# Linear attention with a mixture of experts on one core: the attention stage rebuilt to work one 128-token chunk at a time

**Profiler page.** The page is one execution under the profiler, slowest core; times in us unless marked ns, Lnnn a source line. Parts: engine busy times, 40 slices in busy tenths (PEclk is TensorE's granted clock), DMA queues, the critical chain, the costliest instruction groups (busy, mean ns, idle before and its releaser), DMA issues.

```text
span 903.8 us, 22156 instructions
## 1 busy us (share of the span) xinstructions
PE 793.8 (88%) x6822; PEld 693.4 (77%) x6822; DVE 538.1 (60%) x1646; ACT 469.7 (52%) x1195; POOL 479.1 (53%) x564
## 2 busy tenths in 40 slices
PE   2765789999999999999799999999999999999600
PEld 1543578788888887788599989999999999999600
DVE  6885987767777777677434444444444444443276
ACT  4786657667676776665244444444444444444200
POOL 2230267777766677600555656666666666665500
PEclk9898899999999999999899999999999999999955
DMA  5899144444444455543067677788877777777199
GB/s 171 253 271 245 66 141 120 119 120 114 123 115 135 123 135 126 125 125 139 22 207 244 216 244 240 241 245 239 247 237 246 242 242 241 242 237 228 43 385 356
DMA packets 124403, 171.99 MB, mean 190 GB/s; under 512 B 13376, under 2 KB 91088, under 8 KB 124368
## 3 DMA queue, kind: packets, MB, share of 16 engines
q1 hardware_dynamic: 110736, 142.47, 52.9%
q0 software_dynamic: 13632, 29.09, 9.9%
HBM read 125.67 MB, written 41.65 MB: 185 GB/s over the span
## 4 chain that ended last, share of the span: by engine, by line
PE 77%; DVE 9%; DMA 8%; issue 2%; ACT 1%; DVEq 1%; SPq 1%; POOL 0%; POOLq 0%; ACTq 0%
PE bank L662 21%; PE bank L651 20%; PE bank L544 15%; PE bank L532 5%; PE bank L601 4%; DMA big<-y_rows 3%; PE bank L610 3%; PE bank L641 3%; PE bank L597 2%; DMA seq<-kept 2%; PE bank L553 1%; DMA kept<-energy_sb 1%; DVE gate_all L1173 1%; PE bank L576 1%; DVE energy_sb L995 1%
## 5 line engine op out<-in xcount | busy, mean ns | idle before, releaser
L792 ACT ACTIVATE energy_sb<-bank,big 128x256 f32<-128x256 f32 x432 | 180.7, 470 | 230.7 <-PE bank L651 228.2
L467 POOL DMA_INDIRECT y_rows<-route_buf x216 | 211.4, 979 | 68.4 <-issue 65.2
L454 POOL DMA_INDIRECT rows_sorted<-big,pos_slot x192 | 194.6, 1014 | 61.3 <-issue 60.5
L662 PEld LDWEIGHTS bank<-big,energy_sb 128*128 128x128 f32 x1728 | 211.0, 193 | 5.7
L651 PE MATMUL bank<-silu,big 128*128 128x256 f32 x864 | 207.7, 384 | 5.4 <-issue 3.4
L662 PE MATMUL bank<-big,energy_sb 128*128 128x128 f32 x1728 | 211.2, 276 | 0.0
L544 PE MATMUL bank<-qm,km 128*128 128x256 f32 (+3 forms) x1024 | 169.6, 320 | 7.6 <-ACT km L742 4.8
L1137 DVE TENSOR_TENSOR route_buf<-bank,big 128x256 f32<-128x256 f32 x108 | 45.9, 425 | 218.9 <-PE bank L662 218.9
L651 PEld LDWEIGHTS bank<-silu,big 128*128 128x128 f32 x864 | 157.8, 193 | 23.3 <-issue 5.8
L544 PEld LDWEIGHTS bank<-qm,km 128*128 128x128 f32 x1024 | 156.0, 195 | 16.5 <-issue 4.0
L995 DVE TENSOR_TENSOR energy_sb<-bank,cst 128x512 f32<-128x512 f32 (+3 forms) x256 | 113.4, 486 | 47.3 <-PE bank L544 47.3
(11 more groups left out here) (113 smaller groups left out, 751.6 us busy)
## 6 DMA issues: line engine op xcount, KB each, us to landing
big<-experts SPq DMA_DIRECT2D x108, 578.0 KB, 3.8
v_rows<-kept SPq DMA_DIRECT2D x64, 256.0 KB
route_buf<-rows_sorted SPq DMA_DIRECT2D x108, 130.0 KB, 3.1
big<-y_rows SPq DMA_DIRECT2D x16, 768.0 KB, 8.1
seq<-kept SPq DMA_DIRECT2D x16, 512.0 KB, 4.2
km<-x SPq DMA_DIRECT2D x16, 256.0 KB, 3.1
big<-roped SPq DMA_DIRECT2D x16, 256.0 KB, 3.5
kept<-roped SPq DMA_DIRECT2D x16, 256.0 KB, 2.5
```

Of the source, the lines that this page charges most:

```text
L454: pool.indirect_dma_start(rows_sorted, bass.IndirectOffsetOnAxis(pos_slot[:, k, t:t + 1], 0), big_rows[:, t, :], None).then_inc(scattered, 16)
L467: pool.indirect_dma_start(y_rows, bass.IndirectOffsetOnAxis(ring_x[j][:, c, D:D + 1].bitcast(U32), 0), ring_y[j][:, c, :], None).then_inc( ...
L662: mm = pe.matmul(bank[6 + j % 2][:, c * D:(c + 1) * D], hid[j % 2][:, f, c * P:(c + 1) * P], ring_w[j][:, W_DOWN + f * D:W_DOWN + (f + 1) ...
L792: op = act.activation(hid[j % 2][:, f, :], bank[2 + 2 * (j % 2) + f // 2][:, (f % 2) * MT:(f % 2 + 1) * MT], ACT.Gelu, bias=ring_w[j][:, W ...
```

**Starting point.**

| | before |
|---|---|
| time, median of 3 runs | 901.02 us (900.33 to 903.49) |
| the profiled execution: its time / its span | 905.7 / 903.8 us |
| TensorE matmul busy (share of the span) | 793.8 us (88%) |
| VectorE busy | 538.1 us (60%) |
| ScalarE busy | 469.7 us (52%) |
| GpSimd busy | 479.1 us (53%) |
| mean granted TensorE clock | 0.954 |

**Computes.**

```python
xn = _layernorm(x, axis=-1)                      # x: (16, 512, 128)
# attention, h = 16 heads of hd = 8
q = silu(xn @ Wq); k = silu(xn @ Wk); v = xn @ Wv      # split into heads
q, k = _lrpe(q, theta), _lrpe(k, theta)          # [t cos, t sin]: 16 features a head
energy = einsum('bhnd,bhmd->bhnm', q, k) * tril  # no softmax
out = einsum('bhnm,bhmd->bhnd', energy, v)       # heads joined: (b, n, 128)
out = (out @ Wo) * sigmoid(xn @ G1 @ G2)
attn = _layernorm(out) * gamma + beta
# experts: the best 3 of 12 for each token, softmax of their logits as weights
ffn = sum_k w_k * (gelu(xn @ Wup[e_k] + bup[e_k]) @ Wdown[e_k] + bdown[e_k])
return x + attn + ffn
```

**Modification.** Stage A no longer computes values and gates: it projects the router's logits alone, writes the normalised rows in place in `big`, and sends only the transpose to HBM. It is written out, not looped. Stage B projects queries and keys (four products of 128 columns) and values and gates (one product of 256 columns) for one chunk, three chunks ahead. The weights of queries and keys are reordered so that four heads lie in each group of 32 partitions; the energy is then 32 products of 32 rows by 64 columns, one for each key block `j`, row group `g` and half `a`, with `roped` read directly, and only the keys are masked, by pairs. `vmask` is zeroed once; for each chunk the values go to HBM and come back into its diagonal blocks by four DMAs. The state is applied in eight products of 32 columns, not two of 64. The gate becomes tanh(x/2), with 1 added and the half taken elsewhere. The loop of stage B has one batch in its body. Stages B's and C's buffers no longer share SBUF. The diff, cut to its core:

```diff
+LAG = 3
+SLOTS_B = 4
+CAT = 2 * D + E
...
+    kept_T = nc.dram_tensor("kept_T", (B, P, S), F32, kind="Internal").ap()
+    kept_v = nc.dram_tensor("kept_v", (NT, P, D), F32, kind="Internal").ap()
...
+        xt = [sb(f"xt{c}", [P, P]) for c in range(SLOTS_B)]
+        v_sb = [sb(f"v_sb{c}", [P, D]) for c in range(SLOTS_B)]
+        vmask = [sb(f"vmask{c}", [P, KB, D]) for c in range(SLOTS_B)]
+        roped = [sb(f"roped{c}", [P, 4, P]) for c in range(SLOTS_B)]
+        km = [sb(f"km{h}", [P, 2, KB, 2, KW]) for h in range(2)]
...
+            def load_x(b):
+                wait(sp, xn_ready, CH * (b - 3))
+                sp.dma_start(xin[b % 4], x_t[b]).then_inc(x_loaded[b % 4], 16)
+            def keep_T(b):
+                sp.wait_ge(xnT_ready, b + 1)
+                sp.dma_start(kept_T[b], xnT_st[b % 4]).then_inc(xnT_kept[b % 4], 16)
+            def load_xt(b, c):
+                wait(sp, vg_done, CH * b + c - 3)
+                sp.dma_start(xt[c][:], at(kept_T, b)[:, c * P:(c + 1) * P]).then_inc(xt_loaded[c], 16)
+            def keep_v(b, c):
+                wait(sp, vg_ready, CH * b + c + 1)
+                sp.dma_start(at(kept_v, CH * b + c), v_sb[c][:]).then_inc(v_kept[c], 16)
+            def load_vmask(b, c):
+                wait(sp, v_kept[c], 16 * (b + 1))
+                for r in range(R):
+                    sp.dma_start(vmask[c][KW * r:KW * (r + 1), :, KW * r:KW * (r + 1)],
+                                 at(kept_v, CH * b + c)[:, KW * r:KW * (r + 1)].rearrange("(j m) w -> m j w", m=KW)
+                                 ).then_inc(vmask_loaded[c], 16)
...
+            def stage_b(b):
+                last = known(b, B - 1)
+                for c in range(CH):
+                    if not (last and c == CH - 1):
+                        load_vmask(b + (c + 1) // CH, (c + 1) % CH)
+                    if not (last or known(b, B - 2) and c >= 2):
+                        load_xt(b + (c + 6) // CH, (c + 6) % CH)
+                    if not (last and c >= 2):
+                        keep_v(b + (c + 2) // CH, (c + 2) % CH)
...
+            stage_b(0)
+            sp.wait_ge(slots_ready, K + 2)
+            for j in range(RING):
+                load_expert(0, j)
+            with sp.Fori(1, B - 2) as n:
+                stage_b(n)
+            stage_b(B - 2)
+            stage_b(B - 1)
...
+            for c in range(SLOTS_B):
+                pool.memset(vmask[c][:], 0.0).then_inc(vmask_zeroed, 1)
+            for b in range(B):
+                j = b % 4
+                pool.wait_ge(mv_ready, b + 1)
+                rsqrt(rstd[j][:], CH).then_inc(rstd_done, 1)
+                pool.wait_ge(rstd_done, b + 1)
+                pool.tensor_tensor(shift[j][:], shift[j][:], rstd[j][:], ALU.mult).then_inc(rstd_ready, 1)
...
+            def project(b, c):
+                m = CH * b + c
+                wait(pe, silu_ready, m)
+                wait(pe, xt_loaded[c], 16 * (b + 1))
+                for i in range(4):
+                    mm = pe.matmul(QK_BANK[:, i * P:(i + 1) * P], wqk[:, i, :], xt[c][:], start=True, stop=True)
+                mm.then_inc(qk_done, 1)
+            def values_gates(b, c):
+                wait(pe, vg_ready, CH * b + c)
+                pe.matmul(KV_BANK[:, 0:2 * D], xt[c][:], wcat[:, 0:2 * D], start=True, stop=True).then_inc(vg_done, 1)
+            def energy(b, c):
+                m = CH * b + c
+                wait(pe, energy_ready, 2 * m)
+                wait(pe, masked_ready, m + 1)
+                for j in range(KB):
+                    for g in range(G):
+                        rows = slice(32 * g, 32 * g + 32)
+                        for a in range(2):
+                            mm = pe.matmul(bank[g][64 * a:64 * a + 64, span(j)],
+                                           km[c % 2][rows, a, j, :, :].rearrange("p x m -> p (x m)"),
+                                           roped[c][rows, 2 * a, KW * j:P], start=True, stop=True)
+                mm.then_inc(energy_done, 1)
             def out_proj(t, c):
                 wait(pe, oT_ready, t + 1)
...
-                wait(pe, gated_ready, t)
-                pe.matmul(PROJ_BANK[:, 0:D], oT[c % 2][:], wo_sb[:], start=True, stop=True).then_inc(proj_done, 1)
+                pe.matmul(PROJ, oT[c % 2][:], wo_sb[:], start=True, stop=True).then_inc(proj_done, 1)
...
+            def chunk(b, c):
                 t = CH * b + c
-                silus = 4 * (b + 1) + (0 if last else (0, 2, 4, 4)[c])
+                last = known(b, B - 1)
+                if not (known(b, 0) and c == 0):
+                    out_proj(t - 1, c - 1)
+                if not (last and c == CH - 1):
+                    energy(b + (c + 1) // CH, (c + 1) % CH)
                 if c < CH - 1:
-                    wait(pe, ktok_ready, (CH - 1) * b + c)
-                    wait(pe, silu_ready, silus)
-                    wait(pe, roped_ready, 4 * (b + 1))
+                    wait(pe, vg_ready, t + LAG if not last else min(t + LAG, NT))
+                    if last:
+                        wait(pe, ktok_ready, (CH - 1) * b + c)
                     for a in range(2):
-                        mm = pe.transpose(KT_BANK[:, a * P:(a + 1) * P], roped[u][:, 2 * a + 1, c * P:(c + 1) * P],
-                                          const("ident"))
+                        mm = pe.transpose(KV_BANK[:, a * P:(a + 1) * P], roped[c][:, 2 * a + 1, :], const("ident"))
                     mm.then_inc(kt_done, 1)
-                if c < CH - 1:
-                    energy(n, u, c + 1)
-                elif not last:
-                    energy(n + u, 1 - u, 0)
-                if not (first and c == 0):
-                    out_proj(t - 1, (c - 1) % 2)
-                if not last and c < 2:
-                    wait(pe, silu_ready, 4 * (b + 1) + 2 * c)
-                    qk_proj(n + u, 1 - u, 2 * c)
-                    wait(pe, ktok_ready, (CH - 1) * b + c + 1)
-                    qk_proj(n + u, 1 - u, 2 * c + 1)
-                wait(pe, energy_ready, 3 * (t + 1))
-                wait(pe, vmask_ready, t + 1)
-                wait(pe, oT_ready, t)
+                if not (last and c > 0):
+                    project(b + (c + LAG) // CH, (c + LAG) % CH)
+                wait(pe, gated_ready, t)
+                wait(pe, energy_ready, 2 * (t + 1))
+                wait(pe, vmask_loaded[c], 16 * R * (b + 1))
                 if c > 0:
                     wait(pe, state_ready, (CH - 1) * b + c)
                     for a in range(2):
-                        pe.matmul(O_BANK[64 * a:64 * a + 64, 0:P], state_sb[(c - 1) % 2][:, a, :],
-                                  roped[u][:, 2 * a, c * P:(c + 1) * P], start=True, stop=False, skip_group_check=True)
+                        for g in range(G):
+                            pe.matmul(O_BANK[32 * g:32 * g + 32, 0:P],
+                                      state_sb[(c - 1) % 2][:, a, g:P:G],
+                                      roped[c][:, 2 * a, :], start=(a == 0), stop=False, skip_group_check=True)
                 for j in range(KB):
                     for g in range(G):
-                        mm = pe.matmul(O_BANK[32 * g:32 * g + 32, KW * j:P], vmask[c % 2][:, G * j + g, :],
-                                       sb_energy(c % 2, j)[:, g, :], start=(c == 0 and j == 0), stop=(j == KB - 1),
+                        mm = pe.matmul(O_BANK[32 * g:32 * g + 32, KW * j:P], vmask[c][:, j, g:D:G],
+                                       energy_of(c % 2)[:, g, span(j)], start=(c == 0 and j == 0), stop=(j == KB - 1),
                                        skip_group_check=True)
                 mm.then_inc(o_done, 1)
                 if c < CH - 1:
                     wait(pe, ktok_ready, (CH - 1) * b + c + 1)
-                    wait(pe, state_ready, (CH - 1) * b + c)
                     for a in range(2):
-                        mm = pe.matmul(S_BANK[:, a * P:(a + 1) * P], ktok[:, a * P:(a + 1) * P], v_in[u][:, c, :],
+                        mm = pe.matmul(S_BANK[:, a * P:(a + 1) * P], ktok[:, a * P:(a + 1) * P], v_sb[c][:],
                                        start=(c == 0 and a == 0), stop=True, skip_group_check=True)
                     mm.then_inc(state_done, 1)
+                if not (last and c > 0):
+                    values_gates(b + (c + LAG) // CH, (c + LAG) % CH)
...
+            def normalise(b):
+                act.wait_ge(rstd_ready, b + 1)
                 for c in range(CH):
-                    act.activation(xn_st[j][:, c * D:(c + 1) * D], xin[j][:, c, :], ACT.Identity,
-                                   bias=shift[j][:, c:c + 1], scale=rstd[j][:, c:c + 1]).then_inc(xn_ready, 1)
-            def gates(n, j):
-                b = 4 * n + j
-                wait(act, v_kept[j], 16 * n)
-                wait(act, logits_ready, b - 3)
-                for c in range(CH):
-                    wait(act, cat_done, CH * b + c + 1)
```

(203 more changed lines are left out.)

386 lines of the change are left out of this document (108 added, 278 removed).

**Effect.** The kernel now needs 4.3% less time.

The changed kernel took 862.43 us (median of 4 runs, 860.98 to 864.19) against 901.51 us before (median of 4): a ratio of 0.9565, 95% interval 0.954 to 0.959. The profiled execution's span fell from 903.8 to 859.1 us.

A forecast was written before the change was run, and what follows sets the result against it. TensorE was taken to bound stage B; 28 us from 64 chunks plus 22 from stage A and the start of stage B gave 50 us off 901, so 851 us, with 825 to 885 in 8 cases of 10.

The forecast's parts named there:

- TensorE bounds the attention stage: Stage B: TensorE is busy for 97.74 of 100 us; ScalarE and VectorE, at 67 and 71, stay below it.
- The energy falls to 1.5 us a chunk: Stage B: energy from 2.51 us a chunk to 1.5, a saving of 1.0, at the output product's 24 ns an instruction.
- The added work costs 0.58 us a chunk: Stage B: values and gates add 0.48 us, smaller query, key and state products some 0.1 us.
- 4.7 was forecast: Stage B: a chunk falls from 5.13 us to about 4.7, and 64 chunks save 28 us.
- 12 for the wait: Stage A: the 12.07 us wait for the values to be kept goes away, counted as 12 us.
- 5 for the batches: Stage A: the batches gain 5 us, with half the DMA bytes gone at a DMA share of 0.91.
- 5 for the attention's start: Start of stage B: 5 us gained, as VectorE has less attention work beside the routing.
- VectorE holding stage A back: Stage A: VectorE is busy for 16.93 of 20 us and its statistics remain, which limits the gain.
- The values' way through HBM is never waited for: Stage B: the values' way through HBM has about two chunks of time, so no wait is expected.
- Scatters stay hidden: Stage B: GpSimd issues no scatter after 400 us, stage B runs to 420; both move forward, so scatters stay hidden.
- stage C and the tail are unchanged: After the attention: stage C and the tail keep their time.
- The strongest counter-case: Stage B: row groups do not overlap; energy about 3.3 us, chunk 6.5, kernel 967 us; chance of slower 0.09.

**Why the prediction was right, and where its steps missed.**

The main cause of the gain is that the energy's small products of different row groups (32 of the 128 partitions each) run at the same time. It brought the energy from 2.41 to 0.95 us a chunk, measured from start to start. With the loops exchanged, so that one row group's products follow each other, the energy took 2.07 us and the kernel 918.0 us, slower than before the change. With all 128 rows in each product it took 2.59 us and 946.9 us. The exchanged loops also keep eight products in a row in one bank of PSUM, where TensorE's results go; with all rows the banks change as in the kernel after, so changing banks alone does not give the overlap, and whether it is needed beside the row groups stays open. Of the 44.7 us by which the two profiled executions differ, 31.0 are in the 48 steady chunks. A further 17.9 us come ahead of the first output product; their account below is read from the traces alone, as no run took stage A's changes apart.

- **TensorE bounds the attention stage, before and after.** Right: it was busy for 99.94 of 100 us in the steady stretch after. With only one of the four loads that bring a chunk's values into `vmask`, the chunk took 4.54 us, against 4.58.
- **The energy falls to 1.5 us a chunk, by the rate of the output product, 24 ns an instruction.** The mechanism was right and the size too cautious: 0.95 us, 15 ns an instruction. The output product has four places in the array to run side by side (four column groups). The energy has eight (four row groups by two column halves), and the order of its loops passes through all of them. The prediction called its 64 instructions twice the old number; the trace before has 16 a chunk, so they are four times as many. The sum used 64 and is not touched.
- **The added work costs 0.58 us a chunk.** Too low: by starts, on average over a batch, values and gates took 0.46 us, queries and keys 1.02 against 0.91, the state 0.09 more, the rest some 0.14 more, 0.8 in all. The two errors went opposite ways. The chunk fell by 31.0/48 = 0.65 us, to 4.58, where 4.7 was forecast.
- **Stage A and the way into the attention give 22 us: 12 for the wait for a store of values, 5 for the batches, 5 for the attention's start, with VectorE holding stage A back.** The sum was near and its terms were not, which is luck. The first output product came 17.9 us earlier. The batches gave most of it: the last one's transposes started 16.2 us earlier, as TensorE took a batch every 2.8 us from 37 us on, before every 3.9. VectorE did not hold them back: TensorE was busy for 18.95 of 20 us there, VectorE for 16.39. The store of 12.07 us had kept ScalarE idle for only 5.18, and the way from the last transposes to the counting of the choices even grew, from 13.3 to 15.7 us: VectorE had the choices ready at 66.3 us, but TensorE's program puts the projections of the first three chunks ahead of the counting, and in these it waited 3.58 us for ScalarE, so it counted only from 72.95 us on. From the counting to the first output product 4.1 us were gained.
- **The values' way through HBM is never waited for.** This step failed, and with it the forecast that the attention's start would gain. In the sixth chunk TensorE waited 6.48 us for it. The change also moves the first six expert loads (578 KB each) behind the first batch. Their issues held the SyncE queue for 5.92 us, and that chunk's values, whose loads into `vmask` stand behind them, had landed only when TensorE went on, 9.4 us after the first of these loads was issued. The ten chunks after the first were 3.1 us slower than before. With the expert loads after the attention they took 50.0 us, not 60.1, and the kernel 855.7 us, not 862.4: so this prefetch costs 6.7 us net.
- **Scatters stay hidden, stage C and the tail are unchanged.** Right: the last scatter was issued at 353.4 us and the attention ran to 389; stage C and the tail took 470.2 us, before 469.1.

The forecast was 851 us, and 862.4 came out, 11 us more. By the stretches of the profiled executions, the stretch of the ten chunks fell 7 us short of its part of the forecast (the collision), the part before it 4 and the last five chunks 2, while the 48 steady chunks did 10 better. Nearly 6 us are no step of the argument at all: the profiled executions differ by 44.7 us and the medians by 39.1. The strongest counter-case, row groups that do not overlap, was priced at 3.3 us for the energy and 967 us. The two runs that make it so took 2.59 us and 946.9 with all rows in each product, and 2.07 us and 918.0 with the loops exchanged. So it was the right rival, priced too high.

The Trainium skill, "TensorEngine Tiling (Array Packing)", section "Key Properties", says that different tiles can load weights and multiply in parallel. This trace agrees: 0.95 us with eight tiles in turn, 2.07 us with two. The Trainium skill, "TensorE: Matmul & The Clock Gate", section "Step-by-step: what each phase is for", says that only weight loads are pulled ahead and that the matmuls stay in program order. The exchanged loops agree with that, 2.07 us for the same products: here products overlapped only with their neighbours in the stream.

**What to carry to other kernels.**

Products over few rows are worth splitting by row group only if neighbours in the instruction stream use different groups: put the loop over groups and halves innermost, and check it by the time from one group's start to the next one's. Look at each queue in order: a prefetch put "early" into a queue that also carries a short round trip can delay that round trip, here by 5.92 us of issues and by loads of 16 KB that took up to 9 us to land behind it. A chain of waits that runs through a queue does not show that the queue bounds the kernel; shortening it by 1.5 us a chunk changed a chunk by 0.04 us. And ask of work that is moved from one stage to another what it really cost there: without values and gates, eight instructions of a batch in stage A have 12 columns and not 268, and TensorE spent 1.81 us on them, before 1.91. In the attention the moved work costs 0.46 us a chunk, 1.8 us for the four chunks of a batch.

**What the runs showed of the hardware.**

- Sixty-four matmul instructions of 32 rows by 64 columns, 80 moving columns on average, took 0.95 us in float32 with weight loads; the same over 128 rows took 2.59 us, and in an order that leaves only two tiles side by side 2.07 us. So with only the column halves side by side, more rows cost 0.5 us as well, which I had not expected; its cause was not tried.
- Eight matmul instructions of 12 columns with 128 columns of weights took 1.81 us of TensorE, and eight of 268 columns 1.91 us, both from start to start.
- Issuing one DMA of 16 KB in 128-byte pieces took 0.33 us of the SyncE queue, four of them with what lies between 1.85 us; an expert load of 578 KB took 5.92/6 = 0.99 us. A load of 16 KB behind six of those took 9.07 us to land, in the run with one such load a chunk.
- After its wait of 6.48 us TensorE's output product took 1.32 us, where that of the next chunk took 0.78, and the granted clock was 0.83 from 120 to 140 us. With the expert loads moved, and the wait gone with them, it was 1.00 in the same stretch. The wait cost more than its length: the sixth chunk took 12.56 us, and 4.96 without it.
